# Moving block 0's routing, twelve small DMAs and half of a table across the border between two stages

**Profile.** One profiled execution on the slowest core, in us unless ns is written; L12 is line 12 of the kernel. 1 busy time (PEld: TensorE's weight loads), 2 busy tenths in 40 slices (PEclk: granted clock), 3 DMA queues, 4 the chain that ended last, 5 costly groups with the idle time before them and its releaser, 6 DMA issues.

```text
span 1056.4 us, 22819 instructions
## 1 busy us (share of the span) xinstructions
PE 951.4 (90%) x6365; PEld 805.8 (76%) x6365; DVE 769.3 (73%) x2335; ACT 575.7 (54%) x1344; POOL 397.3 (38%) x571
## 2 busy tenths in 40 slices
PE   4999999999996857999999999975799995999995
PEld 3667667667664446999999999975688884999994
DVE  2677777777773424788888888885788886888883
ACT  1688887888886512443443443431555541666663
POOL 1011111111111011544544544545277551677775
PEclk9999999999998856999999999997899996999998
DMA  7655746646710330110010010000034443677775
GB/s 211 166 147 137 166 112 157 154 104 172 173 37 1 114 116 27 31 49 26 29 48 26 28 49 26 29 5 4 22 107 151 151 156 101 115 125 132 126 130 66
DMA packets 91811, 98.41 MB, mean 93 GB/s; under 512 B 14992, under 2 KB 85472, under 8 KB 91744
## 3 DMA queue, kind: packets, MB, share of 16 engines
q1 hardware_dynamic: 77504, 79.11, 27.9%
q0 software_dynamic: 13680, 17.84, 9.8%
q10 hardware_dynamic: 560, 0.66, 0.2%
HBM read 30.18 MB, written 59.01 MB: 84 GB/s over the span
## 4 chain that ended last, share of the span: by engine, by line
PE 54%; DVE 5%; POOL 2%; issue 1%; ACT 1%; DMA 1%; DVEq 0%; POOLq 0%; ACTq 0%
PE c_out L1346 3%; PE c_turned L1357 3%; PE c_mlp L1350 3%; PE c_hidden L1350 3%; PE c_hidden L1351 3%; PE c_hidden L1352 3%; PE c_mlp L1352 3%; PE c_mlp L1351 3%; PE c_cross L1346 3%; PE m_gate L2144 2%; PE m_gate L2146 2%; PE m_gate L2145 2%; PE c_scores L1346 2%; PE c_turned L1346 1%; PE m_acc L2107 1%
## 5 line engine op out<-in xcount | busy, mean ns | idle before, releaser
L1665 POOL DMA_INDIRECT out<-early_weights,aim x71 | 110.3, 1554 | 60.9 <-DVE weight L2018 33.1
L1162 ACT ACTIVATE f_hidden<-c_hidden,f_b 128x256 f32<-128x256 f32 x128 | 53.7, 470 | 81.4 <-PE c_hidden L1352 81.3
L1350 PE MATMUL c_mlp<-f_w_hi,f_hidden_hi 128*128 128x256 f32 x256 | 81.6, 319 | 15.8 <-DVE f_hidden_lo L1280 15.8
L1640 POOL DMA_INDIRECT sorted_rows<-m_z,slot_i x64 | 69.2, 1081 | 45.7 <-DVE m_z L1852 28.3
L1350 PE MATMUL c_hidden<-y2T_hi,f_w_hi 128*128 128x256 f32 x256 | 78.1, 305 | 0.0
L1352 PE MATMUL c_mlp<-f_w_hi,f_hidden_lo 128*128 128x256 f32 x256 | 73.4, 287 | 0.0
L1351 PE MATMUL c_mlp<-f_w_lo,f_hidden_hi 128*128 128x256 f32 x256 | 73.3, 286 | 0.0
L1351 PE MATMUL c_hidden<-y2T_lo,f_w_hi 128*128 128x256 f32 x256 | 73.2, 286 | 0.0
L1352 PE MATMUL c_hidden<-y2T_hi,f_w_lo 128*128 128x256 f32 x256 | 73.0, 285 | 0.0
L769 PE MATMUL ps_probT<-ident,prob 128*77 128x128 f32 x512 | 67.9, 276 | 3.7 <-ACT prob L500 3.2
L617 DVE TENSOR_REDUCE mx<-ps_scores 128x8 f32<-128x616 f32 x64 | 50.9, 795 | 27.1 <-PE ps_scores L703 27.0
(11 more groups left out here) (348 smaller groups left out, 3088.7 us busy)
## 6 DMA issues: line engine op xcount, KB each, us to landing
sorted_rows<-no_row SPq DMA_DIRECT2D x15, 2340.0 KB, 12.0
m_z<-sorted_rows SPq DMA_DIRECT2D x71, 130.0 KB
early_weights<-expert_chunks SPq DMA_DIRECT2D x8, 640.0 KB, 4.4
combT<-combineT_all SPq DMA_DIRECT2D x16, 256.0 KB, 2.3
slT<-slots_all SPq DMA_DIRECT2D x16, 256.0 KB, 2.5
out<-x_all SPq DMA_DIRECT2D x8, 512.0 KB
x_all<-x SPq DMA_DIRECT2D x15, 256.0 KB, 11.0
f_w_stage<-L_xattn_w SPq DMA_DIRECT2D x4, 512.0 KB, 3.6
```

Of the source, the lines that this page charges most:

```text
L1162: last = act.activation(hf[:, q % 2, j, :], psH[:, q % 2, j, :], ACT.Relu, bias=fb1[:, c_:c_ + 1])
L1350: pe.matmul(out, lh, rh, start=start, stop=False, skip_group_check=shared)
L1640: pool.indirect_dma_start(out=sorted_rows[:, :], in_=zn[:, b % 3, t, :], in_offset=None, out_offset=bass.IndirectOffsetOnAxis(ap=slot_i[:, ...
L1665: pool.indirect_dma_start(out=self.out[:, :], in_=xo[:, i % XO, :], in_offset=None, compute_op=ALU.add, out_offset=bass.IndirectOffsetOnAx ...
```

**Starting point.**

| what | value |
|---|---|
| median of 3 runs | 1054.52 us (1053.87 to 1058.98) |
| the profiled execution | 1058.14 us, span in the trace 1056.4 us |
| PE busy over the span | 951.4 us, 90% |
| DVE, ACT, POOL busy | 73%, 54%, 38% |
| mean granted clock of PE | 0.951 of full speed |
| span, drain of the third stage | about 690 to 754 us |
| span, blocks of the fourth stage | about 754 to 890 us |
| span, tiles of the experts | about 893 to 1056 us |

**Task.**

```python
x = x + jnp.tanh(g_xattn[0]) * _L0_xattn_ref(_layernorm(x), ...)   # first stage
x = x + jnp.tanh(g_ffn[0]) * _L0_ffn_ref(_layernorm(x), ...)       # second
x = x + jnp.tanh(g_xattn[1]) * _L1_xattn_ref(_layernorm(x), ...)   # third: self attention, cross attention, ReLU MLP
x = x + jnp.tanh(g_ffn[1]) * _L1_ffn_ref(_layernorm(x), ...)       # fourth, below

def _L1_ffn_ref(x, gate_w, W1, W2, Ws1, Ws2):      # 8 experts, top 2, H = 192, shared width 384
    xf = x.reshape(-1, D)
    scores = jax.nn.softmax(xf @ gate_w.T, axis=-1)
    top_vals, top_idx = jax.lax.top_k(scores, 2)
    w_dense = jnp.zeros((T, E)).at[jnp.arange(T)[:, None], top_idx].set(top_vals)
    h = jnp.einsum('td,ehd->teh', xf, W1)
    y, g = jnp.split(h, 2, axis=-1)
    eo = jnp.einsum('teh,edh->ted', y * jax.nn.silu(g), W2)
    z = jnp.einsum('te,ted->td', w_dense, eo)
    return (z + _gated_mlp(xf, Ws1, Ws2)).reshape(x_shape)
```

**Patch.**

- `order` has a new sequence and new lags. `turn_z`, `logits`, `zf_out`, `z_hi`, `z_lo` and `top_two` of block 0 are taken out of it and stand ahead of it; TensorE now also runs pieces of its fourth-stage program inside the third stage (`turn_z(0, 0)`, `turn_z(0, 1)`, `logits(0)`), and so do ACT and DVE with what belongs to them.
- The twelve DMAs to `begun` stood in front of `rstd(0)` in GpSimd's program, inside the drain; now they stand behind `rstd(1)`, and that runs when GpSimd's third stage is over.
- `tile_table` is cut in two: rows and owners of the tiles (`table`), and the flags of the turns (`tile_flags`, step `flags`, at the end of the order). TensorE waits for the first part only. Their scratch lies in another buffer.
- The loads of the first four tiles wait for the scatters of block 7 only if the number of expert 0's rows before block 7 is below 512; later tiles wait for all scatters.
- GpSimd's last waits for the additions to the output are left to SP, which had the same waits.

```diff
-            third["tensor"](pe)
-            tensor_last(pe)
+            program = tensor_last(pe)
+            third["tensor"](pe, program)
+            deque(program, 0)
...
 (GpSimd in the third stage)
-                                  ahead=ahead(program, [(NB - 3, 2), (NB - 2, 1)])), NB)
+                                  ahead=ahead(program, [(NB - 3, 1), (NB - 3, 4)])), NB)
 (ScalarE)
-                                 ahead=ahead(program, [(NB - 3, 1), (NB - 3, 2), (NB - 3, 3), (NB - 2, 4)])), NB)
+                                 ahead=ahead(program, [(NB - 3, 1), (NB - 3, 2), (NB - 3, 3), (NB - 2, 0), (NB - 2, 2), (NB - 2, 4)])), NB)
 (VectorE)
-                                 ahead=ahead(program, [(NB - 3, 1), (NB - 3, 3), (NB - 2, 0), (NB - 2, 1), (NB - 2, 2), (NB - 2, 3),
-                                                       (NB - 1, 1), (NB - 1, 3)])), NB)
+                                 ahead=ahead(program, [(NB - 3, 1), (NB - 3, 2), (NB - 3, 3), (NB - 3, 4), (NB - 2, 0), (NB - 2, 1),
+                                                       (NB - 2, 2), (NB - 2, 3), (NB - 2, 4)])), NB)
 (TensorE)
-                                mlp_in=mlp_in, mlp_out=mlp_out), NB)
+                                mlp_in=mlp_in, mlp_out=mlp_out,
+                                ahead=ahead(program, [(NB - 2, 1), (NB - 2, 3), (NB - 1, 0)])), NB)
...
-        order = [(ROUTE, "z_hi"), (SHARED, "tanh"), (LATE, "expert_lo"), (SHARED, "hidden_lo", 0), (ROUTE, "z_lo"),
-                 (LATE, "down", 1), (LATE, "expert_hi"), (SHARED, "hidden_hi", 0), (AHEAD, "scatter"),
-                 (SHARED, "silu", 1), (LATE, "down", 2), (AHEAD, "rows_in"), (SHARED, "silu", 2), (ROUTE, "logits"),
-                 (SHARED, "hidden", 1), (ROUTE, "later_rstd"), (AHEAD, "zf_out", 0), (SHARED, "hidden_hi", 1),
-                 (SHARED, "up", 2), (LATE, "result"), (ROUTE, "top_two"), (SHARED, "hidden_hi", 2),
-                 (SHARED, "table"), (AHEAD, "turn_z", 0), (ROUTE, "up", 0), (SHARED, "hidden", 2),
-                 (AHEAD, "turn_z", 1), (SHARED, "hidden_lo", 1), (ROUTE, "ranks"), (SHARED, "down", 0),
-                 (ROUTE, "later_stats"), (SHARED, "hidden_lo", 2), (ROUTE, "places"), (ROUTE, "silu", 0),
-                 (AHEAD, "zf_out", 1), (ROUTE, "up", 1), (ROUTE, "hidden", 0), (ROUTE, "weights")]
+        order = [(SHARED, "hidden_lo", 2), (SHARED, "table"), (ROUTE, "zf_out", 1), (AHEAD, "scatter"),
+                 (ROUTE, "hidden", 0), (ROUTE, "turn_z", 1), (ROUTE, "z_hi"), (SHARED, "ranks"),
+                 (SHARED, "hidden_hi", 0), (SHARED, "silu", 2), (SHARED, "hidden_hi", 1), (LATE, "down", 1),
+                 (AHEAD, "rows_in"), (SHARED, "up", 2), (LATE, "down", 2), (ROUTE, "weights"), (ROUTE, "logits"),
+                 (ROUTE, "hidden", 1), (ROUTE, "places"), (LATE, "expert_hi"), (AHEAD, "z_lo"),
+                 (ROUTE, "hidden_lo", 0), (ROUTE, "later_stats"), (LATE, "expert_lo"), (ROUTE, "hidden", 2),
+                 (SHARED, "result"), (SHARED, "hidden_hi", 2), (ROUTE, "up", 0), (AHEAD, "turn_z", 0),
+                 (AHEAD, "top_two"), (ROUTE, "silu", 0), (ROUTE, "up", 1), (AHEAD, "zf_out", 0), (SHARED, "down", 0),
+                 (ROUTE, "hidden_lo", 1), (ROUTE, "tanh"), (AHEAD, "later_rstd"), (ROUTE, "silu", 1), (LATE, "flags")]
...
+            landed = lambda j, blocks: 16 * 2 * BT * len(range(j, blocks, 3))
+            last = (NBLK - 1) % 3
             for j in range(3):
-                sp.wait_ge(sent[j].sem, 16 * 2 * BT * len(range(j, NBLK, 3)))
-            sp.wait_ge(table.sem, 3)
+                sp.wait_ge(sent[j].sem, landed(j, NBLK - 1))
+            sp.wait_ge(hold_done.sem, 1)
+            hold = sp.value_load(hold_i[0:1, 0:1], min_val=0, max_val=16 * 2 * BT)
+            sp.wait_ge(sent[last].sem, hold + landed(last, NBLK - 1))
+            alone(sp)
+            sp.wait_ge(table.sem, 1)
             for i in range(XT):
+                if i == BT:
+                    sp.wait_ge(sent[last].sem, landed(last, NBLK))
...
-            for j in range(XO):
-                pool.dma_start(self.begun[j:j + 1, :], halves[0:1, :]).then_inc(xo_out[j].sem, 16)
             rstd(0)
             yield
             rstd(1)
+            for j in range(XO):
+                pool.dma_start(self.begun[j:j + 1, :], halves[0:1, :]).then_inc(xo_out[j].sem, 16)
...
+            turn_z(0, 0)
+            yield
+            turn_z(0, 1)
+            yield
+            logits(0)
+            yield
+            unrolled(pe, order, dict(turn_z=later(turn_z), logits=later(logits), ranks=ranks, up=up, down=down), NBLK)
-            pe.wait_ge(table.sem, 3)
+            pe.wait_ge(table.sem, 2)
```

More of the change, by code:

```diff
@@ L135, in ahead, with later @@
     return step
+def later(step):
+    return lambda b, *part: step(b, *part) if b else None
 def turns(eng, schedule, n):
@@ L1340, in vector_third, with tensor_third @@
                                  y3_scale=y3_scale, x3=x3,
-                                 ahead=ahead(program, [(NB - 3, 1), (NB - 3, 3), (NB - 2, 0), (NB - 2, 1), (NB - 2, 2), (NB - 2, 3),
-                                                       (NB - 1, 1), (NB - 1, 3)])), NB)
-        def tensor_third(pe):
+                                 ahead=ahead(program, [(NB - 3, 1), (NB - 3, 2), (NB - 3, 3), (NB - 3, 4), (NB - 2, 0), (NB - 2, 1),
+                                                       (NB - 2, 2), (NB - 2, 3), (NB - 2, 4)])), NB)
+        def tensor_third(pe, program):
             def mm(out, lhsT, rhs, start=True, stop=True):
@@ L1499, in phase_d @@
         extra, weight, aim_i = sb("weight_second", [P, AIMS]), sb("weight", [P, AIMS]), sb("aim", [P, AIMS], U32)
+        hold_i = sb("hold_first_tiles", [P, 1], mybir.dt.int32)
         tsum = sb("top_sum", [P, BT])
@@ L1510, in phase_d @@
         xo = early[:, 0:XO * D].rearrange("p (s d) -> p s d", d=D)
[L1511 to L1515, removed]
+        turned_rows = zf[:].rearrange("p k q -> p (k q)")
+        past = turned_rows[:, 0:XT * NE1].rearrange("p (i e) -> p i e", e=NE1)
+        shifted = turned_rows[:, 0:8 * XG].rearrange("p (g k) -> p g k", k=8)
+        rungs = turned_rows[:, XT * NE1:(XT + NT) * NE1].rearrange("p (e n) -> p e n", n=NT)
+        turned_flags = turned_rows[:, (XT + NT) * NE1:(XT + NT) * NE1 + 16 * XF].rearrange("p (g k) -> p g k", k=16)
         psT, psR = self.ps(c, "m_turned", [P, TB]), self.ps(c, "m_router", [P, BT, P])
@@ L1535, in phase_d @@
         t_step = sig("m_table_step")
-        table, weight_step, tanh_done = sig("m_table"), sig("m_weight_step", WEIGHT_STEPS), sig("m_tanh")
+        hold_done, table, weight_step, tanh_done = sig("m_hold"), sig("m_table"), sig("m_weight_step", WEIGHT_STEPS), sig("m_tanh")
         xz_in = [sig(f"x_z_in{j}", 1, 16) for j in range(BT)]
@@ L1644, in later_rstd @@
             def later_rstd(b):
-                if b in (0, 2):
+                if b in (1, 3):
                     rstd(b // 2 + 2)
@@ L1667, in gpsimd_last @@
                     .then_inc(xo_out[i % XO].sem, 16)
-            for i in range(XT - XO, XT):
-                added(pool, i)
         def scalar_last(act):
@@ L1737, in scalar_last @@
             yield
[L1739 to L1743, removed]
+            zf_out(0, 0)
+            yield
+            zf_out(0, 1)
+            z_hi(0)
+            yield
+            unrolled(act, order, dict(rows_in=later(rows_in), zf_out=later(zf_out), z_hi=later(z_hi), tanh=tanh, silu=silu, hidden_hi=hidden_hi,
                                       expert_hi=expert_hi), NBLK)
@@ L1869, in places @@
                 dve.tensor_copy(slot_i[:, f % 2], slot_f[:]).then_inc(slot_done.sem, 1)
+                if f == NBLK - 2:
+                    dve.tensor_scalar(hold_i[:], base[:, NBLK - 1, 0:1], float(TB), float(16 * 2 * BT), ALU.is_lt, ALU.mult)\
+                       .then_inc(hold_done.sem, 1)
             def z_lo(b):
@@ L1936, in tile_table, with tile_flags @@
                 dve.tensor_copy(pack_i[:], owner_pack[:]).then_inc(table.sem, 1)
+            def tile_flags():
                 step = lambda n: dve.wait_ge(t_step.sem, n)
+                per_tile = lambda ap: spread(ap.rearrange("p (a e) -> p a e", a=1), 1, XT)
                 ends = base[:, 1:, :].rearrange("p b e -> p e b")
@@ L1952, in tile_table @@
                 dve.tensor_tensor(meet[:, 0:NE1 - 1], last_from[:, 0:NE1 - 1], first_to[:, 1:NE1], ALU.is_le).then_inc(t_step.sem, 1)
-                dve.tensor_tensor(met, spread(tile_f[:].rearrange("p (i a) -> p i a", a=1), 2, NE1), per_tile(upto[:]), ALU.is_ge)\
+                dve.tensor_tensor(past, spread(tile_f[:].rearrange("p (i a) -> p i a", a=1), 2, NE1), per_tile(upto[:]), ALU.is_ge)\
                    .then_inc(t_step.sem, 1)
@@ L1957, in tile_table @@
                 step(23)
-                dve.tensor_tensor(met, met, per_tile(meet[:]), ALU.mult).then_inc(t_step.sem, 1)
```

(34 more changed lines are left out.)

**Effect.** New time over old: 0.9796, so faster.

The changed kernel takes 1036.0 us (median of 9 runs, 1031.6 to 1038.49), the kernel before 1056.95 us (median of 10, 1053.57 to 1059.92). The ratio is 0.9796, with a 95% interval of 0.9774 to 0.9819, which is 21.6 us less at the median before (the two medians themselves differ by 20.95 us). The profiled execution took 1032.79 us, with a span of 1031.1 us; TensorE's mean granted clock rose from 0.951 to 0.963.

What follows compares the result with a forecast made beforehand. The prediction took TensorE, 90% busy, to bound the kernel, with gains only at the two borders the change touches. Its terms summed as 8 + 4 + 4 + 2 = 18 us, so 1036.5 us, range 1028 to 1046 us.

Steps and rivals of the forecast that it cites:

- The stall in the drain: Third stage's drain: moving GpSimd's small DMAs and block 0's scale elsewhere removes 8 us of TensorE's 9.0 us wait.
- The gap at the end of the drain: End of drain: block 0's low part ready earlier lets first `up` steps fill 4 of 6.1 us TensorE idle.
- The clock: TensorE: a stalled TensorE showed a lower clock, 0.75 in one stretch; fewer stalls estimated to give 2 us.
- The end of the blocks: After block 7: last hidden rows ahead of the table on VectorE remove TensorE's 9.7 us wait; 4 us counted.
- GpSimd's waits at the very end: Very end of the kernel: these waits are only moved, for no gain.
- The rival: Blocks: new step sequence starves TensorE 3.5 us in each of 8, costing 28 us, 1064.5 us; slower given 0.06.

**Why the prediction was right, and which terms were off.**

The forecast was 1036.5 us; the kernel takes 1036.0. The main cause is that GpSimd no longer keeps TensorE waiting in the drain of the third stage: GpSimd had issued twelve small DMAs for 6.48 us and computed block 0's scale ahead of the high part of the MLP's hidden rows, and TensorE stood 9.0 us for them. With these two moved alone, in the kernel before, the drain fell from 75.0 to 63.6 us; in the whole change it takes 64.5. That the forecast came within 0.5 us is in part luck. It took 18 us off a median of 1054.5 us, and the change took about 21 us off one of 1057: the gains in the drain, at the border and at the very end were counted too low, the end of the blocks too high, and the two medians before differ by 2.4 us.

- The stall in the drain, behind GpSimd's small DMAs and scale, counted as 8 us: mechanism right, term too low. The drain lost 10.5 us. With the issues alone moved, the drain lost 6.7 us and the kernel took 0.9936 of the time before; with the scale moved too, another 4.7 us. About 1 us of these 11.4 is clock and not waiting: TensorE's matmuls of the drain took 55.0 us instead of 56.0, at a mean granted clock of 0.95 instead of 0.91. (The issuing ended at 730.24 us and not at 730.1, as the prediction read it; nothing hangs on that.)
- The Trainium skill, "DMA: Bandwidth & Descriptors", section "SWDGE vs HWDGE vs iDMA", says that GpSimd's own processors compute the descriptors of the DMAs it issues. What the trace shows is that its queue is held meanwhile: twelve issues took 6.48 us, 0.54 us each, and its next instruction began at their end. What GpSimd does in that time the trace does not show.
- The gap at the end of the drain, counted as 4 us of idle time that earlier routing of block 0 would fill: mechanism right, term mis-sized. The border, from the last MLP matmul to the first `up` step, went from 9.6 to 1.8 us. TensorE was idle for 5.5 us of it before and for none now, and the turning of block 0's rows left it too, into the drain. With block 0's early routing undone it was 6.9 us, so the routing gave 5.1 us. The other 2.7 us stayed won without it: the change had also taken two `stats` steps, about 1.3 us of statistics and 0.4 us of averages each, out of VectorE's last turn, and the chain of waits no longer passes through them. That this is the cause is read from the chains; no run moved these steps alone. The prediction did not count them.
- The clock, estimated at 2 us for a TensorE that stalls less: a little low. With the early routing undone, the blocks' first 4 us ran at a granted clock of 0.50, and blocks and table took 139.1 instead of 136.3 us. TensorE's idle time there is 12.9 us either way and its busy time 126.2 instead of 123.4, so these 2.8 us are clock, which the change saves by not stopping TensorE at the border. Against the kernel before, the same stretch has 2.4 us less of busy time, and the 1 us in the drain, counted with the drain above, comes on top. The Trainium skill, "TensorE: Matmul & The Clock Gate", Part 1, says that the slow clock is the default state and activity releases it. These windows agree: 0.50 behind a stretch in which TensorE was busy for 3.3 of 6.9 us, and 1.00 where it had not stopped.
- The end of the blocks, counted as 4 us: wrong. The step that failed was that putting the last hidden rows ahead of the table would take 9.7 us of waiting away and give back only the half table and the last expert's weights. In the changed trace TensorE waits 8.0 and 3.3 us instead. VectorE's row of work, first half table (6.5 us), two experts' weights (1.4 us each), last `result` (1.3 us), second half table (4.9 us), runs without a pause from 853.5 us to the first tile, so reordering changed which part TensorE waits for; the prediction had put the first half of the table, one expert's weights and the `result` at nothing. TensorE's idle time from the blocks' start to the first tile is 12.9 us before and after, so this term gave nothing, and the 2.5 us by which the stretch is shorter are the clock's. With the table left in one part that idle time was 15.3 us and the stretch 2.5 us longer (138.73 instead of 136.26), so cutting it did pay, and the rest of the change used that up. No run undoes the earlier loads of the first four tiles or the new order of the steps alone.
- GpSimd's waits at the very end, said to be moved for nothing: off by 1 to 2 us. From the experts' last tile to the end the kernel before and the two runs built on it took 15.6 to 15.8 us, the changed kernel and the three built on it 13.9 to 14.5. In the four traces without GpSimd's closing waits the span ends 5.9 to 6.2 us after the end of GpSimd's last instruction, in the three with them 7.2 to 7.4 us. No run took these waits away alone, so the cause is argued, not shown.
- The rival, that the new sequence starves TensorE in the blocks, did not come: in the blocks TensorE was busy through every window from 760 to 840 us, in both kernels. The tiles took 147.6 and 147.7 us.

**What to carry to other kernels.**

GpSimd was held for 0.54 us by each small DMA that it issued here. Where a queue that issues DMAs also carries work of the critical path, issues without urgency belong behind that work, at a place where the engine has something to wait for anyway. But look at who waits for what stands behind them: the same twelve issues put into GpSimd's idle time still cost 4.3 us, because a scale behind them had ScalarE waiting, the hidden rows stood behind that, and TensorE, once stopped, ran its matmuls at a lower granted clock for 2.7 of these 4.3 us. At the end of a stage, count one engine's whole row of work to the next stage's start before expecting anything of a new order.

**What was not expected of the hardware.**

The work ahead of the drain of the third stage, with the same instructions, took 662.7 to 670.5 us in the seven traces, a spread of 7.8 us or 1.2%. A difference of a few microseconds in a single execution says little here, while the stretches from one matmul to another repeat within a few tenths (138.8 us in three traces whose edits did not touch it).

The scale's power step on GpSimd, the same 128x8 operation, took from 1.67 to 2.86 us in these traces.
